# Frequency stage of a long convolution, rebuilt per pair of slots with separate real and imaginary tiles

**Profile.** How to read it: one execution, slowest core, us unless ns; L and a number is a source line. 1 busy time by engine, 2 the same in 40 slices (tenths; PEclk the granted TensorE clock), 3 DMA queues, 4 the chain that set the end, 5 groups by cost and what they waited for, 6 DMA issues and landing times. The chain is left out here.

```text
span 2372.7 us, 34849 instructions
## 1 busy us (share of the span) xinstructions
PE 1991.1 (84%) x12336; PEld 1401.1 (59%) x12336; DVE 1494.4 (63%) x2800; ACT 971.9 (41%) x1756; POOL 279.8 (12%) x151
## 2 busy tenths in 40 slices
PE   6999999999999799999959999997566666676444
PEld 5777777777776355555528998896545353252100
DVE  3878778778776466666647888886234335354343
ACT  3444444444443344444435555554323223232222
POOL 1100100100010000000005555451000000000000
PEclk9999999999999899999989999998789878687555
DMA  4133334233332899999977777774889899999999
GB/s 145 60 112 132 111 107 138 103 111 130 106 111 108 240 256 258 259 258 260 260 207 242 244 242 238 229 243 164 313 309 340 342 378 365 409 333 405 380 392 342
DMA packets 309644, 556.45 MB, mean 235 GB/s; under 512 B 27775, under 2 KB 120159, under 8 KB 301154
## 3 DMA queue, kind: packets, MB, share of 16 engines
q1 hardware_dynamic: 300258, 537.45, 67.9%
q10 hardware_dynamic: 9216, 16.78, 1.9%
HBM read 314.67 MB, written 205.91 MB: 219 GB/s over the span
## 5 line engine op out<-in xcount | busy, mean ns | idle before, releaser
L89 PE MATMUL p_pu<-p_xT_high,p_win_high 128*128 128x512 f32 (+1 forms) x816 | 334.6, 410 | 23.5 <-POOL p_xT_low L84 23.2
L91 PE MATMUL p_pu<-p_xT_low,p_win_high 128*128 128x512 f32 (+1 forms) x816 | 318.1, 390 | 0.0
L90 PE MATMUL p_pu<-p_xT_high,p_win_low 128*128 128x512 f32 (+1 forms) x816 | 318.1, 390 | 0.0
L369 ACT ACTIVATE p_t<-p_pu,p_tbias,p_taps 128x512 f32<-128x512 f32 x192 | 149.4, 778 | 385.0 <-PE p_pu L91 384.0
L473 DVE SCALAR_TENSOR_TENSOR p_t<-p_halo,p_taps,p_t 128x128 f32<-128x128 f32 (+1 forms) x384 | 197.2, 518 | 136.3 <-ACT p_t L369 135.2
L473 DVE SCALAR_TENSOR_TENSOR p_t<-p_pu,p_taps,p_t 128x384 f32<-128x384 f32 (+1 forms) x384 | 210.3, 548 | 6.8
L89 PEld LDWEIGHTS p_pu<-p_xT_high,p_win_high 128*128 128x128 f32 x816 | 154.9, 190 | 56.4 <-issue 29.2
L91 PEld LDWEIGHTS p_pu<-p_xT_low,p_win_high 128*128 128x128 f32 x816 | 154.3, 189 | 34.4
L1410 DVE COPY e_taken<-e_pd 128x1024 f32<-128x1024 f32 x64 | 78.4, 1225 | 151.8 <-PE e_pd L1343 151.5
L90 PEld LDWEIGHTS p_pu<-p_xT_high,p_win_low 128*128 128x128 f32 x816 | 155.0, 190 | 27.4
L1355 PE MATMUL e_pd<-e_taken,e_ff 128*32 128x128 f32 x2048 | 86.4, 323 | 94.7 <-DMA e_ff<-in_L_ffn_f 91.0
(11 more groups left out here) (119 smaller groups left out, 3822.7 us busy)
## 6 DMA issues: line engine op xcount, KB each, us to landing
s_I<-e_out SPq DMA_DIRECT2D x64, 1024.0 KB, 8.1
s_SV<-p_sout SPq DMA_DIRECT2D x128, 256.0 KB, 2.0
q_av<-s_SV SPq DMA_DIRECT2D x64, 512.0 KB, 4.3
q_v_x<-q_v SPq DMA_DIRECT2D x128, 256.0 KB, 4.2
s_Z<-q_z SPq DMA_DIRECT2D x128, 256.0 KB, 3.4
o_zin<-s_Z SPq DMA_DIRECT2D x64, 512.0 KB, 3.6
e_ff<-in_L_ffn_f SPq DMA_DIRECT2D x64, 512.0 KB, 8.5
e_inter<-s_I SPq DMA_DIRECT2D x32, 1024.0 KB, 12.4
```

The source lines that it names most:

```text
L89: pe.matmul(out, a[0], b[0], start=start, stop=False)
L90: pe.matmul(out, a[1], b[0], start=False, stop=False)
L91: return pe.matmul(out, a[0], b[1], start=False, stop=stop)
L369: nc.scalar.activation(t[r][m % 2][:], pu[(W + n) % 3][:], ACT.Identity, bias=tbias[:, w:w + 1], scale=taps[:, w, 2:3]).then_inc(t_ok, 1)
```

**Old kernel.**

| what | before |
|---|---|
| median of 3 runs | 2383.75 us |
| the profiled execution's own time | 2374.5 us |
| span of its profile | 2372.7 us |
| frequency stage, first DMA issue to last `q_z` copy | 781.0 to 1222.1 us |
| TensorE (PE) busy over the span | 1991.1 us (84%) |
| VectorE (DVE) busy | 1494.4 us (63%) |
| ScalarE (ACT) busy | 971.9 us (41%) |
| GpSimd (POOL) busy | 279.8 us (12%) |
| 900 to 1000 us, inside the stage: PE, DVE, ACT, POOL | 97.1, 66.9, 44.2, 0.0 us |
| 900 to 1000 us: DMA engines' mean busy share, rate | 0.93, 259 GB/s |

**Task.**

```python
L, D, HID = 8192, 512, 64
h = jnp.sin((jnp.sin((pe @ W1 + b1) * f1) @ W2 + b2) * f2)     # (L, 64)
k = (h @ W3 + b3) * jnp.exp(-t[:, None] * deltas[None, :])       # the filter, (L, 512)
Vf = jnp.fft.rfft(v_padded, n=2 * L, axis=0)
Kf = jnp.fft.rfft(k, n=2 * L, axis=0)
out = jnp.fft.irfft(Vf * jnp.conj(Kf), n=2 * L, axis=0)[:L] + bias
```

**Modification.** A pair of slots is now handled as a whole. The transform writes the real parts of both slots into one tile (`pv[0]`, 64 partitions for each slot) and the imaginary parts into another, with 64-column products in the two halves of the array's columns. The filter's spectrum likewise gives one real and one imaginary tile for each pair (the first pair has a third one), so there are two `pg` tiles a pair in place of four, and `ph` has half the columns. The complex product is four VectorE products of unlike tiles; GpSimd does the subtraction and the addition. The exchange of halves (`turn`, `v_x`) is gone. The inverse multiplies with 64 rows of the array for each slot and adds real and imaginary parts in `pz`, one pair later than before. Loads, stores and what they move are otherwise the same, but for one constant more and the layout of the constant rows `ONES`.

```diff
-    NA, NH, NV, NG, NY, NT2, NZ = 4, 3, 3, 3, 4, 2, 3
+    NA, NH, NV, NG, NY, NT2, NZ = 4, 3, 4, 3, 3, 2, 3
     B = N2
+    LAG = 2
...
-        fwd, fwd_h, inv = sb("fwd", [P, 2, P]), sb("fwd_h", [P, 2, 4 * B]), sb("inv", [P, 2, P])
+        fwd, inv = sb("fwd", [P, 2, P]), sb("inv", [P, 2, 2, P])
+        fwd_h, fwd_x = sb("fwd_h", [P, 2, 2 * B]), sb("fwd_x", [P, 2, B])
...
-        h_a = [sb(f"h_a{s}", [P, 2, 4 * B], F32R) for s in range(NH)]
-        h_b = [sb(f"h_b{s}", [HID + 3, 2, 4 * B], F32R) for s in range(NH)]
+        h_a = [sb(f"h_a{s}", [P, 3, 2 * B], F32R) for s in range(NH)]
+        h_b = [sb(f"h_b{s}", [HID + 3, 3, 2 * B], F32R) for s in range(NH)]
         v = [sb(f"v{s}", [P, 2, D]) for s in range(NV)]
-        v_x = [sb(f"v_x{s}", [P, 2, D]) for s in range(NV)]
-        y = [sb(f"y{s}", [P, D]) for s in range(NY)]
-        y2 = [sb(f"y2{s}", [P, D]) for s in range(NT2)]
+        y = [sb(f"y{s}", [P, 2, D]) for s in range(NY)]
+        y2 = [sb(f"y2{s}", [P, 2, D]) for s in range(NT2)]
         z = [sb(f"z{s}", [P, 2, D]) for s in range(NZ)]
         pv = [ps(f"pv{s}", [P, D]) for s in range(2)]
-        ph = ps("ph", [P, 2, 4 * B])
+        ph = ps("ph", [P, 3, 2, B])
         pg = [ps(f"pg{r}", [P, D]) for r in range(NG)]
         pz = [ps(f"pz{s}", [P, D]) for s in range(2)]
...
+        def blocks(p):
+
+            return 3 if p == 0 else 2
+
+        def products(p):
+
+            last = 2 if p == 0 else 0
+            return ((0, 0, y, 0), (last, 1, y, 1), (1, 1, y2, 0), (1, 0, y2, 1))
+
+        def tile(p, r):
+
+            return r if p == 0 else 2 * p + 1 + r
+
+        def consumed(k):
+
+            if k < 3:
+                return (1, 4, 2)[k]
+            p, r = (k - 1) // 2, (k - 1) % 2
+            return 4 * p + (2, 4)[r]
...
-            def turn(p):
-                s = p % NV
-                sp.wait_ge(v_ok, ONE + 2 * p + 2)
-                if p >= NV:
-                    sp.wait_ge(g_used, ONE + 4 * (p - NV) + 4)
-                sp.dma_start(v_x[s][0:N2], v[s][N2:2 * N2]).then_inc(turned[s], 16)
-                sp.dma_start(v_x[s][N2:2 * N2], v[s][0:N2]).then_inc(turned[s], 16)
...
-            for p in range(-2, PAIRS + 1):
+            for p in range(-2, PAIRS + LAG):
                 if 0 <= p and p + NA < PAIRS:
                     load(p + NA)
-                if 0 <= p + 2 < PAIRS:
-                    turn(p + 2)
-                if 0 <= p - 1:
-                    store(p - 1)
+                if 0 <= p - LAG:
+                    store(p - LAG)
                 if 0 <= p and p + NH - 1 < PAIRS:
...
-            def transform(n):
-                p, a = n // 2, n % 2
+            pe.wait_ge(consts, ONE + 16 * 4)
+
+            def transform(p):
                 s = p % NA
-                if a == 0:
-                    pe.wait_ge(loaded[s], ONE + (p // NA + 1) * 32)
-                if n >= 2:
-                    pe.wait_ge(v_ok, ONE + n - 1)
-                pe.matmul(pv[a][:], fwd[:, 1 if n else 0, :], av[s][:, a, :], start=True, stop=True
-                          ).then_inc(v_ps, 1)
+                pe.wait_ge(loaded[s], ONE + (p // NA + 1) * 32)
+                for r in range(2):
+                    if p:
+                        pe.wait_ge(v_ok, ONE + 2 * (p - 1) + r + 1)
+                    for a in range(2):
+                        m = pe.matmul(pv[r][a * B:(a + 1) * B, :], fwd[:, 1 if 2 * p + a else 0, r * B:(r + 1) * B],
+                                      av[s][:, a, :], start=True, stop=True)
+                    m.then_inc(v_ps, 1)
 
             def spectra(p):
                 s = p % NA
@@ -648,44 +664,46 @@
                     pe.wait_ge(h_ok, ONE + p)
                     pe.wait_ge(h_high, ONE + p)
                 for a in range(2):
-                    n = 2 * p + a
-                    m = pe.matmul(ph[:, a, :], ah[s][:, a, :], fwd_h[:, 1 if n else 0, :], start=True, stop=True)
+                    m = pe.matmul(ph[:, 0:2, a, :], ah[s][:, a, :], fwd_h[:, 1 if 2 * p + a else 0, :], start=True, stop=True)
+                    if p == 0:
+                        m = pe.matmul(ph[:, 2, a, :], ah[s][:, a, :], fwd_x[:, a, :], start=True, stop=True)
                 m.then_inc(h_ps, 1)
 
-            def filters(n):
-                p, a = n // 2, n % 2
+            def filters(p):
                 s = p % NH
-                if a == 0:
-                    pe.wait_ge(h_high, ONE + p + 1)
-                    pe.wait_ge(h_ok, ONE + p + 1)
-                    pe.wait_ge(ones_got[s], ONE + (p // NH + 1) * 16)
+                pe.wait_ge(h_high, ONE + p + 1)
+                pe.wait_ge(h_ok, ONE + p + 1)
+                pe.wait_ge(ones_got[s], ONE + (p // NH + 1) * 16)
+                for r in range(blocks(p)):
+                    k = tile(p, r)
+                    if k >= NG:
+                        pe.wait_ge(g_used, ONE + consumed(k - NG))
+                    pe.matmul(pg[k % NG][:], h_a[s][:, r, :], w_a[:], start=True, stop=False)
+                    pe.matmul(pg[k % NG][:], h_b[s][:, r, :], w_b[:], start=False, stop=True).then_inc(g_ps, 1)
+
+            def inverse(p):
+                pe.wait_ge(y_ok, ONE + 2 * p + 2)
+                if p:
+                    pe.wait_ge(z_ok, ONE + 2 * p)
                 for r in range(2):
-                    m = 2 * n + r
-                    if m >= NG:
-                        pe.wait_ge(g_used, ONE + m - NG + 1)
-                    c = slice(2 * r * B, 2 * (r + 1) * B)
-                    pe.matmul(pg[m % NG][:], h_a[s][:, a, c], w_a[:], start=True, stop=False)
-                    pe.matmul(pg[m % NG][:], h_b[s][:, a, c], w_b[:], start=False, stop=True).then_inc(g_ps, 1)
-
-            def inverse(n):
-                pe.wait_ge(y_ok, ONE + n + 1)
-                if n >= 2:
-                    pe.wait_ge(z_ok, ONE + n - 1)
-                pe.matmul(pz[n % 2][:], inv[:, 1 if n else 0, :], y[n % NY][:], start=True, stop=True
-                          ).then_inc(z_ps, 1)
-
-            for p in range(-2, PAIRS + 1):
-                for a in range(2):
-                    if 0 <= p + 2 < PAIRS:
-                        transform(2 * (p + 2) + a)
-                    if 0 <= p < PAIRS:
-                        if p == 0 and a == 0:
-                            pe.wait_ge(w_ok, ONE + 2)
-                        filters(2 * p + a)
-                    if 0 <= p - 1:
-                        inverse(2 * (p - 1) + a)
-                    if a == 0 and 0 <= p + 1 < PAIRS:
-                        spectra(p + 1)
+                    for a in range(2):
+                        c = slice(a * B, (a + 1) * B)
+                        m = pe.matmul(pz[a][:], inv[c, 1 if p else 0, r, :], y[p % NY][c, r, :],
+                                      start=(r == 0), stop=(r == 1))
+                        if r:
+                            m.then_inc(z_ps, 1)
+
+            for p in range(-2, PAIRS + LAG):
+                if 0 <= p + 2 < PAIRS:
+                    transform(p + 2)
+                if 0 <= p + 1 < PAIRS:
+                    spectra(p + 1)
+                if 0 <= p < PAIRS:
+                    if p == 0:
+                        pe.wait_ge(w_ok, ONE + 2)
+                    filters(p)
+                if 0 <= p - LAG:
+                    inverse(p - LAG)
...
-            def keep_v(n):
-                p, a = n // 2, n % 2
-                act.wait_ge(v_ps, ONE + n + 1)
+            def keep_v(p, r):
+                act.wait_ge(v_ps, ONE + 2 * p + r + 1)
                 if p >= NV:
                     act.wait_ge(g_used, ONE + 4 * (p - NV) + 4)
-                    act.wait_ge(turned[p % NV], ONE + (p // NV) * 32)
-                nc.scalar.copy(v[p % NV][:, a, :], pv[a][:]).then_inc(v_ok, 1)
+                nc.scalar.copy(v[p % NV][:, r, :], pv[r][:]).then_inc(v_ok, 1)
...
+        @block.gpsimd
+        def _(pool):
+            for p in range(PAIRS):
+                for r in range(2):
+                    pool.wait_ge(g_used, ONE + 4 * p + 3 + r)
+                    pool.tensor_tensor(y[p % NY][:, r, :], y[p % NY][:, r, :], y2[p % NT2][:, r, :],
+                                       (ALU.subtract, ALU.add)[r]).then_inc(y_ok, 1)
...
             def low_h(p):
-                s = p % NH
+                s, n = p % NH, blocks(p)
                 dve.wait_ge(h_high, ONE + p + 1)
-                split_low(dve, h_b[s][0:HID], ph[0:HID], h_a[s][0:HID]).then_inc(h_ok, 1)
-
-            def multiply(n):
-                p, a = n // 2, n % 2
-                if a == 0:
-                    dve.wait_ge(v_ok, ONE + 2 * p + 2)
-                    dve.wait_ge(turned[p % NV], ONE + (p // NV + 1) * 32)
-                if n >= NY:
-                    dve.wait_ge(z_ps, ONE + n - NY + 1)
-                if n >= NT2:
-                    dve.wait_ge(y_ok, ONE + n - NT2 + 1)
-                for r, (dst, by) in enumerate(((y[n % NY], v), (y2[n % NT2], v_x))):
```

(174 more changed lines are left out.)

**Outcome.** Faster: a run takes 3.1% less time than it did.

The kernel after takes 2308.49 us, median of 4 runs (2304.99 to 2312.54), against 2383.17 us (2378.69 to 2384.84, 4 runs) for the kernel before: a ratio of 0.969, with a 95% interval of 0.9668 to 0.9713, so 74.7 us less.

What follows compares the result with a forecast made beforehand. TensorE was taken to bound the frequency stage. A pair's period falls from 6.60 us to a likely 5.4, gaining about 1.2 us x 64 = 77 us, less 2 us of longer drain: 2308 us, range 2270 to 2350.

Steps and rivals of the forecast that it cites:

- the extra 0.5 us: Transform and inverse bursts: time beyond 1.72 us each, estimated at up to 0.4 us a burst, within 5.4 us a pair.
- the sum: Frequency stage, TensorE: 6.2 us of array time a pair before, becoming 4.9 to 5.7 us after, 5.4 likely.
- -0.96 and -0.4 us a pair: Frequency stage, TensorE: four float32r filter products go (-0.96 us) and the spectrum products halve (-0.4 us).
- The halves run side by side: Transform and inverse: half-array products run at the same time on both halves, 1.72 us a burst before end costs.
- up to 0.4 us at their ends, where one half has no partner: Transform and inverse bursts: unpartnered passes at the ends add an estimated up to 0.4 us to each 1.72 us burst.
- The rest should fit: Other engines, per pair: VectorE loses work, GpSimd's two sums take 2.3 us, DMA engines come near 4.4 us.
- the inverse comes a pair later, so those sums are off the path: Frequency stage: GpSimd's two sums, 2.3 us a pair, are off the path as the inverse runs one pair later.

**Why the prediction was right, and which step was not.**

The prediction said 2308 us (2270 to 2350), a period of 5.4 us a pair of slots; measured were 2308.49 us and 5.36 us. That the two agree within 1 us is in part luck: the extra 0.5 us that the sum holds for the half-array products came out for another reason than the one given, and 0.4 us of gaps were counted as gained without a term of their own.

- **The main cause.** The frequency stage is bound by the array time of TensorE, and the change takes array passes away: four of eight float32r filter products a pair and half of the spectra, because the filter's real and imaginary parts no longer stand twice in a tile. Making the saved filter products again, and nothing else, cost 58.9 us, against a gain of 74.7. Of the 1.24 us by which a pair became shorter, filters and spectra gave 1.17 (2.74 to 1.57 us by starts) and the end of TensorE's gaps some 0.42, while transform and inverse took back 0.35. What the halved spectra are worth was read from the starts and not tried by a run.
- **"-0.96 and -0.4 us a pair" was right for the passes themselves.** The four filter products made again lengthened the period from 5.36 to 6.30 us, by 0.94. But 1.17 us were given back in place of 1.36; the missing 0.2 us are part of what the step that failed, below, had wrong.
- **"The halves run side by side" was right, and needed.** Transform and inverse became twice as many products of half the array. With the inverse kept to one half of the array's rows (the same number and size of products, the second slot's spectrum left out) the kernel took 2410.12 us, slower than before. The Trainium skill says so too ("TensorEngine Tiling (Array Packing)", Key Properties: tiles take loads and products independently); the traces agree, with 1.92 us for a burst on both halves and 3.63 us on one.
- **The step that failed: "up to 0.4 us at their ends, where one half has no partner".** The sum gave each of the two bursts, transform and inverse, up to 0.4 us beyond four steps of 0.43 us, for passes that run alone at its ends. There is no such pass. The stationary operands go in by twos from the first of a burst, and with the inverse queued slot by slot, which by that step would have left nearly every pass without a partner, the kernel took 2308.48 us, the same. What a pair takes beyond its plain passes is 0.55 us: 5.36 less 3.44 for the two bursts, 0.94 for the filter products and half of 0.86 for the spectra. Of this, 0.35 us lie in the bursts (1.92 and 1.87 us against 1.72 each), and 0.20 in spectra and filter products, to which the sum gave nothing. By the starts they lie where the shape of the products changes, between the full array, halves of its rows and halves of its columns. Around the inverse, for one: it starts 0.32 us behind the last filter product in place of 0.23, its first step takes 0.54 us in place of 0.43, and its last two 0.95 in place of 0.86. The likely 5.4 us held 0.56 us for the ends, so the size was near although the reason was not. The Trainium skill ("TensorEngine Tiling (Array Packing)", Key Properties) has the array drained when the tiling mode changes. That would fit these longer steps, but no run here took the changes of shape away, so this cause is argued and not shown. By its own terms the range of a pair was 4.8 to 5.6 us and not 4.9 to 5.7.
- **"The rest should fit" was right, with less room than it sounds.** With the sums back on VectorE the kernel took 2304.90 us, so VectorE had room for all; GpSimd's two sums measured 2.5 us a pair where 2.3 were estimated, and TensorE never waited for them. The DMA engines at 0.82 x 5.36 = 4.4 us a pair are as forecast. But with the exchange put back they filled up and the time rose to 2334.43 us, while taking the exchange out of the kernel before changed nothing (2382.52 us): the exchange was free only as long as TensorE was slower.
- **The gaps of before.** The sum counted 6.2 us of array work in a period of 6.6 and let the rest vanish without a term. It did: PE was busy 97.1 us in 100 before and 100.0 after. In the kernel before, one inverse product of each pair waited for a sum on VectorE (38 waits in 250 us, 7.4 us of idle time), and that sum stood behind the split of the next filter spectrum, for which VectorE itself had waited 1.42 us. In the kernel after there is no such wait. The prediction's only word that bears on it is "the inverse comes a pair later, so those sums are off the path". Dropping the exchange from the kernel before left the gaps where they were (97.10 us), and moving the sums back to VectorE in the kernel after brought none back (100.00 us). That leaves the inverse coming a pair later, or the larger units of work, which were not tried apart.

**What to carry to other kernels.**

Where a stage is bound by the array, count passes: a product that holds the same numbers twice is paid for in full, while twice as many half-array products cost about the same as full ones as long as both halves have work (here 3.79 us against 3.44 a pair). Look also at what the array's few idle moments wait for: here they were some 0.4 us of the 1.24 that a pair gained. Transfers that are free under a slow stage (here nothing gained without them) must be counted again for the faster one (26 us lost with them); run the new kernel with the old traffic before saying that it was worth nothing.

**What the runs showed of the hardware that was not expected.**

- The order in which the program queues products for the two halves made no difference: two passes of 0.43 us at once with the halves in turn, and the same with four passes of one half queued ahead of four of the other (2308.49 and 2308.48 us). The Trainium skill ("TensorE: Matmul & The Clock Gate", Part 3, The mechanism) has matrix products start strictly in the program's order; by that, the second order would have taken some seven steps for four. This measurement differs for products on different halves, and it decides here.
- A DMA share near 1 was not yet the end of the rate: the same bytes a pair went at 258 GB/s with a share of 0.95 in the kernel before and at 292 to 302 GB/s with a share of 1.02 to 1.04 when a faster stage asked for them.
